# Writing the key mask's row straight into the key block, in a gated cross-attention and local-attention kernel

## The chip, the cores and the metric

One core of a Trainium2 chip runs the whole program in one launch. The metric is the device time of one execution in microseconds (us). The core has five engines that run their own instruction streams and wait for each other through semaphores: PE (TensorE, matrix products and transposes), DVE (VectorE), ACT (ScalarE), POOL (GpSimd) and SP (SyncE, here only DMA issue). A change below 0.2% can't be told from none.

## The reference, cut to what matters

The input x has 16 batches of 256 tokens, 128 wide; the context has 16 batches of 64 rows. Two layers follow each other: cross attention and local attention with a gated MLP, then cross attention and a mixture of experts.

```python
# layer 0 cross attention (16 heads of 8; 64 keys per batch)
scores = einsum('bhqd,bhkd->bhqk', Qh, Kh) / sqrt(DK)
scores = where(causal, scores, -inf)
scores = where(attention_mask != 0, scores, -inf)
attn = softmax(scores)
out = einsum('bhqk,bhkd->bhqd', attn, Vh) ... @ Wo.T
# layer 1 cross attention
energy = where(mask == 0, -1e10, einsum(Q, K) / scale)
x = softmax(energy) V ... @ Wfc.T + bfc

x = x + tanh(g_xattn[0]) * L0_xattn(layernorm(x), ctx, ctx, mask_BxS2_if1, ...)
x = x + tanh(g_ffn[0])   * L0_ffn(layernorm(x), ...)      # two layers of local attention + MLP
x = x + tanh(g_xattn[1]) * L1_xattn(layernorm(x), ctx, ctx, mask_BxS2_ik0, ...)
x = x + tanh(g_ffn[1])   * L1_ffn(layernorm(x), ...)      # 8 experts, top 2
```

## The kernel before, in words

The 4096 tokens are T = 32 tiles of 128, two tiles to a batch. The work is a software pipeline of stages that are written out by hand: setup, cross attention of layer 0 (starts at step 0), local attention and MLP twice, cross attention of layer 1 (starts at step 170), experts (step 205). In every step each engine issues, for each stage, the pieces of several tiles: tile s-1 is normalised, s-2 is projected, s-3 is scored, s-4 goes through the softmax, and so on. The order of the instructions on an engine is the order of the code in the functions `tensor`, `scalar`, `vector`, `gpsimd` and `sync` of each stage; nothing is reordered. A wait is a semaphore and a count.

A tile's scores of all 16 heads come from four matmuls into 1024 columns (lines 536 and 537). The queries are split in two rounded parts: `qhh` holds the upper part of the query and `qlm` the lower part of it in rows 0 to 63. The keys stand block-diagonal, head by head, in two blocks per batch, `khl` and `khm`, 1024 columns each. Rows 64 to 127 of `qlm` and `khm` carry the masks: row 64 of `qlm` is all ones, so row 64 of `khm` is a value added to every score of a key (the padding mask), and rows 65 to 127 hold the causal mask. These rows are filled by ACT once per layer (lines 612 and 615).

Row 64 of `khm` changes with the batch. Before the change it comes with the keys: a table `kTm` of 65 rows holds a copy of the keys' upper halves in rows 0 to 63 and the pad values in row 64, and POOL builds `khm` of a batch out of it in two multiplications of 65x512 (line 823), in the step in which the tile is even. In the step of the odd tile it builds `khl` of 128x512 twice from `kT`. To have `kTm`, ACT copies 64x1024 twice behind `kT` at the start (line 388); DVE writes row 64 in two instructions of 1x1024 for layer 0 at the start and again at the head of layer 1's stage (line 455, called from 429 and 673); for layer 1 POOL multiplies the keys by the mask in four pieces of 128x512 (line 473) and copies them to `kTm` in four pieces of 64x512 (line 475), one piece every third step from step 72 on, while the first MLP runs.

In a step of cross attention ACT issues in this order: `h` (622, the normalised tile), in layer 0 `y` (627), `eT` (633), `hT` (639), the exponential (643), `qhh` (653), `onT` (660), `od` (666). DVE issues the subtraction of the maximum `e` (679), the reciprocal, the update of x, `on`, the statistics of one or two tiles (712 to 722), the row maximum (727) and `qlm` (738 or 741), which reads `qhh`. POOL issues the inverse roots of these statistics (755 to 761), for which `h` waits, on even tiles the values' block (800, 803), and the key block.

Of the kernel before, what the change touches and what calls it, by code (L numbers as in the profile page):

```python
# [60 lines left out]
def constants():  # L61
# [13 lines left out]
    own_pad = own.copy()  # L75
    own_pad[HALF] = 1
    c32 = np.concatenate([np.eye(P, dtype=f), own, own_pad, half, iota, cos, sin, tri, causal], 1)
# [31 lines left out]
class Shared:  # L109


    def __init__(self, nc, a, out, ctx):
# [11 lines left out]
        self.own, self.own_pad = c32[:, o:o + XH // 2], c32[:, o + XH // 2:o + XH]  # L124
        o += XH
# [19 lines left out]
        self.kTm = sb("kTm", 2 * B * SC, F32R, HALF + 1)  # L145
# [127 lines left out]
class Setup(Phase):  # L273
# [3 lines left out]
    def __init__(self, g):  # L277
# [3 lines left out]
            self.s_bk, self.s_km, self.s_km0, self.s_mk, self.s_vp, self.s_ve, self.s_vq, self.s_v1, self.s_mr = (g.sem(f"c_{i}") for i in (  # L281
                "key", "val", "id", "tri", "row0", "row1", "mc", "g", "val1", "key1", "bq", "rest", "clear", "tanh", "c16", "k",
                "ks", "kl", "md", "bk", "km", "km0", "mk", "vp", "ve", "vq", "v1", "mr"))
# [24 lines left out]
    def sync(self, sp, l, s):  # L308
        g, a = self.g, self.g.a
        if s == -3:  # L310
            o = P + XH + 2 + E
# [113 lines left out]
    def vector(self, v, l, s):  # L425
        g = self.g
        if s == -3:
            v.wait_ge(self.s_row0, 16)
            self.pad_row(v, 0)
# [17 lines left out]
        if s == 6:  # L447
            v.wait_ge(self.s_row1, 16)
            v.tensor_scalar(g.mask1[:, :], self.maski[1][:, :], 0.0, None, ALU.not_equal).then_inc(self.s_mr, 1)

    def pad_row(self, v, l):

        row = slice(HALF, HALF + 1)
        for i in range(2):
            v.tensor_scalar(self.g.kTm[row, B * SC * i:B * SC * i + B * SC], self.g.mask1[row, :] if l else self.maski[0][row, :], 0.0,
                            -1e10 * XD ** 0.5 if l else PADDED, ALU.is_equal, ALU.mult).then_inc(self.s_mk, 1)

    def gpsimd(self, p, l, s):
# [25 lines left out]
class Cross(Phase):  # L484
# [5 lines left out]
    def __init__(self, g):  # L490
        super().__init__(g, "x")
        self.s_z, self.s_h, self.s_hc, self.s_q, self.s_qc, self.s_kb, self.s_cr, self.s_qr, self.s_vb, self.s_s, \
            self.s_e, self.s_t, self.s_tc, self.s_o, self.s_oc, self.s_w, self.s_up, self.s_sm, self.s_ot, self.s_on, \
            self.s_nt, self.s_nc, self.s_ln, self.s_ly, self.s_rs, self.s_hn, self.s_yn, self.s_xb = (g.sem(f"x_{i}") for i in (
                "z", "h", "hc", "q", "qc", "kb", "cr", "qr", "vb", "s", "e", "t", "tc", "o", "oc", "w", "up", "sm",
# [24 lines left out]
    def tensor(self, pe, l, s):  # L520
# [3 lines left out]
        if 0 <= n < T:  # L524
# [3 lines left out]
            pe.wait_ge(self.s_kb, k + 2 - k % 2)  # L528
            pe.wait_ge(self.s_cr, 4 * (l + 1))
# [76 lines left out]
    def scalar(self, act, l, s):  # L606
# [157 lines left out]
    def gpsimd(self, p, l, s):  # L764
# [42 lines left out]
        if 0 <= n < T:  # L807
            k, b = T * l + n, n // 2
            blk, keys, own, rows = ((self.khm, g.kTm, g.own_pad, HALF + 1), (self.khl, g.kT[l], g.own, P))[n % 2]
            after(p, self.s_s, T * l + 2 * b - 2)  # L810
            if n == 0:
                p.wait_ge(self.s_cr, 4 * (l + 1))
                p.wait_ge(self.setup.s_id, 16)
                p.wait_ge(self.setup.s_mk, 2 * l + 2)
                if l:
                    p.wait_ge(self.setup.s_km, 8)
                else:
                    p.wait_ge(self.setup.s_km0, 2)
# [797 lines left out]
```

## Time and profile before

| what | value |
|---|---|
| three runs | 1219.32, 1220.67, 1221.45 us, median 1220.67 |
| the profiled execution | 1219.32 us, span 1217.5 us, mean granted PE clock 0.976 |
| PE busy | 1124.1 us (92%) |
| PE weight loads | 959.9 us (79%) |
| DVE busy | 1021.5 us (84%) |
| ACT busy | 931.0 us (76%) |
| POOL busy | 873.4 us (72%) |
| HBM | 9.64 MB read, 2.10 MB written, 10 GB/s over the span |

A profile row gives the start and the duration in us, the engine, the line of the kernel, the operation, out<-in with their shapes, and in square brackets how long the engine was idle just before and what ended that. "x2" is two instructions merged into one row. Consecutive instructions of one engine overlap a little, so the distance from one start to the next is less than the duration. The stages lie at: cross attention of layer 0 from 12 to 165 us, layer 1's from 873 to 1025 us, the first MLP's own stretch from 450 to 510 us.

### The profile page before, as it was taken

To read this page: it belongs to the slowest core of one execution; us is meant where nothing else is said; L and a number is where in the kernel's file an instruction comes from. 1 tells how busy PE (TensorE), PEld (TensorE's weight loads), DVE (VectorE), ACT (ScalarE), POOL (GpSimd) and SP (SyncE) were. 2 spreads that over 40 slices of the span, in tenths; PEclk is the share of its full clock that TensorE was granted. 3 is DMA by queue.
4 is the path that set the end of the run, shared out by engine and by line. 5 is a ranking of instruction groups with operands and counts; after the bars stand their busy time and mean duration, and the time that the engine had idled before them with its cause. 6 is when DMAs were issued, how large, how long until landed. Compare 5 with 4: busy or idle time off the path is not lost.

```text
span 1217.5 us, 34280 instructions
## 1 busy us (share of the span) xinstructions
PE 1124.1 (92%) x11764; PEld 959.9 (79%) x11764; DVE 1021.5 (84%) x2363; ACT 931.0 (76%) x2523; POOL 873.4 (72%) x1148
## 2 busy tenths in 40 slices
PE   6899967999999989968999999989889998999997
PEld 4777745788888879956888888789767777999997
DVE  4899967999999948878999999768889895788887
ACT  4889845999999975648999999855578887666664
POOL 4799938999999954458999999823688882434332
PEclk9999988999999999998999999999989999999999
DMA  6000000000000002100012000001000000000000
GB/s 196 15 2 1 7 11 7 11 10 11 10 11 16 2 8 65 35 16 9 11 28 62 10 9 13 4 21 30 13 1 2 2 2 2 11 13 12 14 13 14
DMA packets 57291, 22.32 MB, mean 18 GB/s; under 512 B 45173, under 2 KB 55585, under 8 KB 57122
## 3 DMA queue, kind: packets, MB, share of 16 engines
q1 hardware_dynamic: 54354, 18.62, 6.2%
q8 instruction: 98, 1.61, 0.5%
q10 hardware_dynamic: 2768, 1.51, 0.4%
q14 instruction: 71, 0.58, 0.2%
HBM read 9.64 MB, written 2.10 MB: 10 GB/s over the span
## 4 chain that ended last, share of the span: by engine, by line
PE 69%; DVE 13%; issue 9%; ACT 6%; POOL 3%; DMA 1%; SPq 0%; DVEq 0%; ACTq 0%; POOLq 0%
PE m_ps_h L1415 7%; PE m_ps_y L1427 7%; PE a_ps_s L915 5%; DVE x_e L679 5%; PE a_ps_b L1007 5%; PE a_ps_t L1018 5%; PE a_ps_a L942 4%; PE a_ps_t L982 4%; PE a_ps_qk L899 4%; PE f_ps_y L1266 3%; PE f_ps_g L1277 3%; PE f_ps_a L1284 3%; PE a_ps_s L954 2%; PE a_ps_qk L900 2%; PE a_ps_qk L901 2%
## 5 line engine op out<-in xcount | busy, mean ns | idle before, releaser
L1070 ACT ACTIVATE a_e<-a_ps_s,a_stat 128x128 f32<-128x128 f32 x512 | 226.7, 477 | 4.4 <-DVE a_stat L1139 4.4
L1205 POOL TENSOR_TENSOR a_stat<-a_stat,small 128x16 f32<-128x16 f32 x64 | 186.9, 2920 | 5.3
L1195 POOL TENSOR_TENSOR a_e<-a_e,a_stat 128x1024 f32<-128x1024 f32 x64 | 121.2, 1893 | 8.4 <-DVE a_stat L1118 8.4
L1070 ACT ACTIVATION_READ_ACCUMULATOR a_e<-a_ps_s,a_stat 128x1 f32 x512 | 115.7, 226 | 0.0
L1313 ACT ACTIVATE f_gl<-f_ps_g,vec 128x128 f32<-128x128 f32 (+1 forms) x192 | 55.8, 361 | 58.8 <-PE f_ps_g L1277 58.8
L727 DVE TENSOR_REDUCE x_stat<-x_ps_s 128x16 f32<-128x1024 f32 x64 | 78.0, 1219 | 25.2 <-PE x_ps_s L537 24.9
L1415 PE MATMUL m_ps_h<-m_hT,w 128*128 128x128 f32 x768 | 94.9, 281 | 0.0
L1213 POOL TENSOR_TENSOR a_rot<-a_rot,a_stat 128x512 f32<-128x512 f32 x64 | 90.4, 1413 | 5.0
L1427 PE MATMUL m_ps_y<-w,m_up 128*128 128x128 f32 x768 | 91.1, 275 | 1.5 <-DVE m_yw L1462 1.5
L1415 PEld LDWEIGHTS m_ps_h<-m_hT,w 128*128 128x128 f32 x768 | 89.7, 194 | 0.0
L1427 PEld LDWEIGHTS m_ps_y<-w,m_up 128*128 128x128 f32 x768 | 88.3, 192 | 1.6 <-issue 1.6
L1135 DVE TENSOR_REDUCE a_stat<-a_ps_s 128x8 f32<-128x1024 f32 x64 | 78.3, 1224 | 13.4 <-PE a_ps_s L915 8.3
L1448 ACT ACTIVATE m_up<-m_ps_h 128x512 f32<-128x512 f32 x96 | 57.1, 598 | 42.4 <-PE m_ps_h L1415 42.4
L1207 POOL TENSOR_TENSOR a_rot<-a_rot 128x512 f32<-128x512 f32 x64 | 82.7, 1292 | 7.2 <-DVE a_rot L1093 7.2
L1091 DVE TENSOR_TENSOR a_rot<-a_ps_qk,a_rtab 128x512 f32<-128x512 f32 x128 | 87.0, 679 | 0.0
L1093 DVE TENSOR_TENSOR a_rot<-a_ps_qk,a_rtab 128x512 f32<-128x512 f32 x128 | 86.9, 679 | 0.0
L264 POOL TENSOR_SCALAR f_st<-f_st 128x1 f32<-128x1 f32 x64 | 16.0, 251 | 92.5 <-DVE f_st L259 92.4
L264 POOL TENSOR_SCALAR m_st<-m_st 128x1 f32<-128x1 f32 x32 | 7.2, 225 | 102.5 <-DVE m_st L259 102.5
L1128 DVE TENSOR_REDUCE a_stat<-a_sq 128x16 f32<-128x1024 f32 x64 | 77.8, 1216 | 1.2 <-ACT a_sq L1077 1.1
L915 PEld LDWEIGHTS a_ps_s<-a_kTr,a_qT 64*64 64x64 f32 x2048 | 55.9, 134 | 27.8 <-issue 27.8
L536 PE MATMUL x_ps_s<-x_khl,x_qhh 128*128 128x512 f32 x128 | 56.6, 442 | 22.4 <-DVE x_e L679 21.7
L679 DVE TENSOR_TENSOR x_e<-x_ps_s,x_stat 128x1024 f32<-128x1024 f32 x64 | 77.2, 1207 | 0.1
(184 smaller groups left out, 3699.1 us busy)
## 6 DMA issues: line engine op xcount, KB each, us to landing
a_h<-y SPq DMA_DIRECT2D x64, 32.0 KB
f_h<-y SPq DMA_DIRECT2D x64, 32.0 KB
out_dram<-x SPq DMA_DIRECT2D x32, 64.0 KB, 1.5
a_h<-y SPq DMA_DIRECT2D x64, 31.8 KB
f_h<-y SPq DMA_DIRECT2D x64, 31.8 KB
w<-in_L_ffn_w_dram SPq DMA_DIRECT2D x2, 768.0 KB, 5.7
x<-in_x_dram SPq DMA_DIRECT2D x1, 768.0 KB, 5.5
wqkv<-in_L_ffn_wqkv_dram SPq DMA_DIRECT2D x1, 768.0 KB, 5.8
```

The lines of the kernel that those rows point to most:

```text
L679: v.tensor_tensor(self.e[n % 2][:, :].rearrange("p (h k) -> p h k", k=SC), ps_s[:, :].rearrange("p (h k) -> p h k", k=SC), self.stat[n % 2 ...
L915: return pe.matmul(dst, self.qT[u][rows, P * pair + WIN * x:P * pair + WIN * x + WIN], ky, start=False, stop=(pair == LP - 1))
L1070: act.activation(self.e[n % 2][:, P * i:P * i + P], ps_s[:, P * i:P * i + P], ACT.Exp, bias=stat[:, 24 + i:25 + i], scale=stat[:, root:roo ...
L1091: v.tensor_tensor(out1, qk, cos_.unsqueeze(1).broadcast_to([P, LH, LD]), ALU.mult).then_inc(self.s_r, 1)
L1093: v.tensor_tensor(out2.rearrange("p h (o d) -> p h o d", o=2), swapped, sin_.rearrange("p (o d) -> p o d", o=2).unsqueeze(1).broadcast_to( ...
L1135: v.tensor_reduce(stat[:, 0:8], ps_s[:, :].rearrange("p (r k) -> p r k", k=P), AX_X, ALU.max, negate=True)\
L1195: p.tensor_tensor(e3, e3, self.stat[n % UNROLL][:, 16:24].unsqueeze(2).broadcast_to([P, 8, P]), ALU.mult)\
L1205: p.tensor_tensor(t[:, 48:64], t[:, 32:48], g.neg_half.broadcast_to([P, 16]), ALU.pow).then_inc(self.s_n, 1)
L1207: p.tensor_tensor(r, r, self.rot2[:, INNER:], ALU.add).then_inc(self.s_n, 1)
L1213: p.tensor_tensor(r, r, t[:, 56:64].unsqueeze(2).broadcast_to([P, LH, LD]), ALU.mult).then_inc(self.s_n, 1)
L1415: m = pe.matmul(self.ps_h[b][:, P * i:P * i + P], g.w1[:, P * c:P * c + P], self.hT[n % 2][:, :], start=True, stop=True)
L1427: m = pe.matmul(self.ps_y[:, D * e:D * e + D], self.up[n % 2][:, P * c:P * c + P], g.w2[:, D * c:D * c + D], start=(i == 0), stop=(i == w ...
```

## The change

`kTm` and the second table of heads `own_pad` go away. POOL builds `khm` (now 64 rows) from `kT` itself. The pad values are computed once per layer into a row of bf16 numbers, `padrow`: for layer 0 by POOL at the start, for layer 1 by DVE at step 6. In every step whose normalised tile is even, ACT copies the batch's 64 values of that row, repeated for 16 heads, into row 64 of `khm`: one ACTIVATE of 1x1024, put between `hT` and the exponential. PE waits for it (`s_pr`) before the scores. The eight POOL pieces in the first MLP become two multiplications of 128x1024, at steps 74 and 80. In row order:

```diff
@@ Setup.copy_k
         act.activation(self.g.kT[l][:, B * SC * i:B * SC * i + B * SC], self.ps_k[l][i][:, :], ACT.Identity,
                        bias=self.g.bk[:, i:i + 1] if l else 0.0).then_inc(self.s_ks, 1)
-        if not l:
-            act.activation(self.g.kTm[0:HALF, B * SC * i:B * SC * i + B * SC], self.ps_k[l][i][0:HALF, :], ACT.Copy)\
-                .then_inc(self.s_km0, 1)
@@ Setup.vector
         if s == -3:
-            v.wait_ge(self.s_row0, 16)
-            self.pad_row(v, 0)
             v.wait_ge(self.s_mc, 32)
...
         if s == 6:
             v.wait_ge(self.s_row1, 16)
             v.tensor_scalar(g.mask1[:, :], self.maski[1][:, :], 0.0, None, ALU.not_equal).then_inc(self.s_mr, 1)
-
-    def pad_row(self, v, l):
-
+            self.pad_row(v, 1)
+
+    def pad_row(self, p, l):
         row = slice(HALF, HALF + 1)
-        for i in range(2):
-            v.tensor_scalar(self.g.kTm[row, B * SC * i:B * SC * i + B * SC], self.g.mask1[row, :] if l else self.maski[0][row, :], 0.0,
-                            -1e10 * XD ** 0.5 if l else PADDED, ALU.is_equal, ALU.mult).then_inc(self.s_mk, 1)
+        p.tensor_scalar(self.g.padrow[l][row, :], self.maski[l][row, :], 0.0, -1e10 * XD ** 0.5 if l else PADDED,
+                        ALU.is_equal, ALU.mult).then_inc(self.s_mk, 1)
@@ Setup.gpsimd
+            p.wait_ge(self.s_row0, 16)
+            self.pad_row(p, 0)
+            p.wait_ge(self.s_mk, 1)
-        c, wait = divmod(s - 2 * T - 8, 3)
-        if 0 <= c < 8 and not wait:
...
-            if c < 4:
-                k = g.kT[1][:, at]
-                p.tensor_tensor(k, k, g.mask1[:, keys], ALU.mult).then_inc(self.s_km, 1)
...
-                p.tensor_copy(g.kTm[0:HALF, at], g.kT[1][0:HALF, at]).then_inc(self.s_km, 1)
+        if s in (2 * T + 10, 2 * T + 16):
...
+            k = g.kT[1][:, B * SC * i:B * SC * i + B * SC]
+            p.tensor_tensor(k, k, g.mask1[:, :], ALU.mult).then_inc(self.s_km, 1)
@@ Cross.tensor
             pe.wait_ge(self.s_kb, k + 2 - k % 2)
+            pe.wait_ge(self.s_pr, k // 2 + 1)
@@ Cross.scalar, behind hT
+        n = s - 1
+        if 0 <= n < T and n % 2 == 0:
+            k, b = T * l + n, n // 2
+            act.wait_ge(self.s_cr, 4 * (l + 1))
+            act.wait_ge(self.setup.s_mk, 1 + l)
+            after(act, self.s_s, k - 2)
+            act.activation(self.khm[b % 2][HALF:HALF + 1, :].rearrange("p (h k) -> p h k", k=SC),
+                           g.padrow[l][HALF:HALF + 1, SC * b:SC * b + SC].unsqueeze(1).broadcast_to([1, XH, SC]), ACT.Copy)\
+                .then_inc(self.s_pr, 1)
@@ Cross.vector
-        if s == -3 and l:
-            v.wait_ge(self.s_kb, T)
-            self.setup.pad_row(v, 1)
@@ Cross.gpsimd
-            blk, keys, own, rows = ((self.khm, g.kTm, g.own_pad, HALF + 1), (self.khl, g.kT[l], g.own, P))[n % 2]
+            blk, rows = ((self.khm, HALF), (self.khl, P))[n % 2]
...
-                p.wait_ge(self.setup.s_mk, 2 * l + 2)
                 if l:
-                    p.wait_ge(self.setup.s_km, 8)
+                    p.wait_ge(self.setup.s_km, 2)
                 else:
-                    p.wait_ge(self.setup.s_km0, 2)
+                    p.wait_ge(self.setup.s_ks, 2)
```

ACT in the middle of layer 0's cross attention, one step of an even normalised tile, before (the line numbers of the two kernels differ; a name's last digit is its buffer):

```order
L622 ACTIVATE x_h0<-x,x_st2 128x128 [waits x_h,x_rs]
L627 ACTIVATE y<-x,x_st2 128x128 [waits x_rs]
L633 ACTIVATE x_eT0<-x_ps_t0 128x1024 [waits x_o,x_t]
L639 ACTIVATE x_hT1<-x_ps_x0 128x128 [waits x_q,x_h]
L643 ACTIVATE x_e1<-x_e1 128x1024 [waits x_sm]
L653 ACTIVATE x_qhh1<-x_ps_q0 128x256 [waits x_s,x_q]
```

and the same step with the change:

```order
L615 ACTIVATE x_h0<-x,x_st2 128x128 [waits x_h,x_rs]
L620 ACTIVATE y<-x,x_st2 128x128 [waits x_rs]
L626 ACTIVATE x_eT0<-x_ps_t0 128x1024 [waits x_o,x_t]
L632 ACTIVATE x_hT1<-x_ps_x0 128x128 [waits x_q,x_h]
L639 ACTIVATE x_khm1<-padrow0 1x1024 [waits x_s,c_mk,x_cr]
L645 ACTIVATE x_e1<-x_e1 128x1024 [waits x_sm]
L655 ACTIVATE x_qhh1<-x_ps_q0 128x256 [waits x_s,x_q]
```

One instruction more stands ahead of the exponential and of `qhh`. In the step between, that of the odd tile, nothing is added.

ACT at the start of the program, from the second filling of masks to the second `h`, before (`kT` is the key table, `c_ps_a` and `c_ps_b` the products it is copied from):

```order
L615 ACTIVATE x_khm<-c 64x1024 x2
L385 ACTIVATE kT<-c_ps_a 128x1024 [waits c_k]
L388 ACTIVATE kTm<-c_ps_a 64x1024
L385 ACTIVATE kT<-c_ps_b 128x1024 [waits c_k]
L388 ACTIVATE kTm<-c_ps_b 64x1024
L622 ACTIVATE x_h<-x,x_st 128x128 [waits x_rs] x2
```

and with the change:

```order
L608 ACTIVATE x_khm<-c 64x1024 x2
L383 ACTIVATE kT<-c_ps_a 128x1024 [waits c_k]
L383 ACTIVATE kT<-c_ps_b 128x1024 [waits c_k]
L615 ACTIVATE x_h<-x,x_st 128x128 [waits x_rs]
L639 ACTIVATE x_khm<-padrow 1x1024 [waits c_mk,x_cr]
L615 ACTIVATE x_h<-x,x_st 128x128 [waits x_rs]
```

The two copies to `kTm` are gone, and the first row copy has moved in between the first and the second `h`.

## Rows read from the trace of the kernel before

**Rows 1.** The page: the chain that ended last, by engine.
```profile
PE 69%; DVE 13%; issue 9%; ACT 6%; POOL 3%; DMA 1%; SPq 0%; DVEq 0%; ACTq 0%; POOLq 0%
```
**Rows 2.** Windows: stretch, length; busy us (instructions) per engine; PE clock; DMA.
```profile
80.00:120.00 40.00, 38.66 (x375) 29.86 (x374) 39.38 (x97) 35.71 (x79) 36.52 (x75) 1.00 0.01 2
...
960.00:1000.00 40.00, 36.91 (x364) 29.76 (x367) 35.80 (x86) 34.64 (x77) 35.05 (x67) 1.00 0.01 2
```
**Rows 3.** Timeline, layer 0's cross attention: start, duration, engine, what, idle before.
```profile
89.10 0.41 DVE L741 TENSOR_TENSOR x_qlm<-x_ps_q,x_qhh 64x256 fp32r<-64x256 f32 x1
...
90.01 0.49 ACT L622 ACTIVATE x_h<-x,x_st 128x128 f32<-128x128 f32 x1 [0.56 <-POOL x_st L761]
...
92.07 0.23 POOL L755 TENSOR_SCALAR x_st<-x_st 128x2 f32<-128x2 f32 x1
...
93.75 0.48 ACT L622 ACTIVATE x_h<-x,x_st 128x128 f32<-128x128 f32 x1
...
95.58 1.06 ACT L643 ACTIVATE x_e<-x_e 128x1024 f32<-128x1024 f32 x1
...
96.54 0.38 ACT L653 ACTIVATE x_qhh<-x_ps_q 128x256 fp32r<-128x256 f32 x1
...
97.30 0.41 DVE L741 TENSOR_TENSOR x_qlm<-x_ps_q,x_qhh 64x256 fp32r<-64x256 f32 x1
```
**Rows 4.** Timeline, layer 1's cross attention, one step.
```profile
955.93 1.06 ACT L643 ACTIVATE x_e<-x_e 128x1024 f32<-128x1024 f32 x1
...
957.37 0.62 ACT L653 ACTIVATE x_qhh<-x_ps_q,small 128x128 fp32r<-128x128 f32 x2 [0.39 <-PE x_ps_q L549]
...
958.07 0.59 DVE L738 SCALAR_TENSOR_TENSOR x_qlm<-x_ps_q,small,x_qhh 64x128 fp32r<-64x128 f32 x2
```
**Rows 5.** Timeline, ACT and DVE: instructions of 1024 columns.
```profile
6.96 2.01 ACT L615 ACTIVATE x_khm<-c 64x1024 fp32r<-64x1024 f32 x2
...
863.65 1.31 DVE L455 TENSOR_SCALAR kTm<-mask 1x1024 fp32r<-1x1024 bf16 x2
```
**Rows 6.** Timeline, layer 0's cross attention, steps 9 and 31.
```profile
55.76 0.38 ACT L653 ACTIVATE x_qhh<-x_ps_q 128x256 fp32r<-128x256 f32 x1
...
56.45 0.41 DVE L741 TENSOR_TENSOR x_qlm<-x_ps_q,x_qhh 64x256 fp32r<-64x256 f32 x1
...
146.55 0.41 DVE L741 TENSOR_TENSOR x_qlm<-x_ps_q,x_qhh 64x256 fp32r<-64x256 f32 x1
```
**Rows 7.** Chain in order of time: start, us, what. Start, then steps 6 and 33.
```profile
12.36 0.92 ACT kTm L388
13.45 2.05 POOL x_khm L823 x2
...
898.86 0.59 DVE x_qlm L738 x2
...
1013.01 0.59 DVE x_qlm L738 x2
```
**Rows 8.** Timeline, DVE at the start.
```profile
15.18 0.18 DVE L714 BATCH_NORM_AGGREGATE x_st<-x_st 128x2 f32<-128x6 f32 x1
```
**Rows 9.** By line (ns min/median/max), timeline, page: the first MLP.
```profile
L473 POOL TENSOR_TENSOR kT<-kT,mask x4: 1148/1152/1156, 450.3 to 475.5; 128x512 fp32r<-128x512 f32 x4
...
L270 DVE TENSOR_SCALAR f_hn<-f_h,f_st x64: 332/346/1069, 435.6 to 870.6; 128x128 f32<-128x128 f32 x64
...
472.30 0.27 PE L1256 MATMUL f_ps_x<-c,f_hn 128*128 128x128 f32 x1
...
474.40 0.27 PE L1256 MATMUL f_ps_x<-c,f_hn 128*128 128x128 f32 x1
...
475.63 1.07 DVE L270 TENSOR_SCALAR f_hn<-f_h,f_st 128x128 f32<-128x128 f32 x1
...
479.12 0.27 PE L1256 MATMUL f_ps_x<-c,f_hn 128*128 128x128 f32 x1
...
L1195 POOL TENSOR_TENSOR a_e<-a_e,a_stat 128x1024 f32<-128x1024 f32 x64 | 121.2, 1893 | 8.4 <-DVE a_stat L1118 8.4
```

More of the change, by code:

```diff
@@ L74, in constants @@
     iota = np.broadcast_to(np.arange(E, dtype=f), (P, E))
-    own_pad = own.copy()
-    own_pad[HALF] = 1
-    c32 = np.concatenate([np.eye(P, dtype=f), own, own_pad, half, iota, cos, sin, tri, causal], 1)
+    c32 = np.concatenate([np.eye(P, dtype=f), own, half, iota, cos, sin, tri, causal], 1)
     x, q = p // WIN, p % WIN
@@ L123, in __init__ @@
         o, nt = P, UPS * 2 * LD
-        self.own, self.own_pad = c32[:, o:o + XH // 2], c32[:, o + XH // 2:o + XH]
-        o += XH
+        self.own = c32[:, o:o + XH // 2]
+        o += XH // 2
         self.halves = c32[:, o:o + 2]
@@ L144, in __init__ @@
         self.vall = [sb(f"vall{l}", B * D) for l in range(2)]
-        self.kTm = sb("kTm", 2 * B * SC, F32R, HALF + 1)
+        self.padrow = [sb(f"padrow{l}", B * SC, BF16) for l in range(2)]
         self.maskc = sb("maskc", B)
@@ L280, in __init__ @@
             self.s_bq, self.s_rest, self.s_clear, self.s_tanh, self.s_c16, self.s_k, self.s_ks, self.s_kl, self.s_md, \
-            self.s_bk, self.s_km, self.s_km0, self.s_mk, self.s_vp, self.s_ve, self.s_vq, self.s_v1, self.s_mr = (g.sem(f"c_{i}") for i in (
+            self.s_bk, self.s_km, self.s_mk, self.s_vp, self.s_ve, self.s_vq, self.s_v1, self.s_mr = (g.sem(f"c_{i}") for i in (
                 "key", "val", "id", "tri", "row0", "row1", "mc", "g", "val1", "key1", "bq", "rest", "clear", "tanh", "c16", "k",
-                "ks", "kl", "md", "bk", "km", "km0", "mk", "vp", "ve", "vq", "v1", "mr"))
+                "ks", "kl", "md", "bk", "km", "mk", "vp", "ve", "vq", "v1", "mr"))
         self.s_x = [g.sem(f"c_x{i}") for i in range(3)]
@@ L310, in sync @@
         if s == -3:
-            o = P + XH + 2 + E
+            o = P + XH // 2 + 2 + E
             o2 = o + 2 * UPS * 2 * LD
@@ L491, in __init__ @@
         super().__init__(g, "x")
-        self.s_z, self.s_h, self.s_hc, self.s_q, self.s_qc, self.s_kb, self.s_cr, self.s_qr, self.s_vb, self.s_s, \
+        self.s_z, self.s_h, self.s_hc, self.s_q, self.s_qc, self.s_kb, self.s_pr, self.s_cr, self.s_qr, self.s_vb, self.s_s, \
             self.s_e, self.s_t, self.s_tc, self.s_o, self.s_oc, self.s_w, self.s_up, self.s_sm, self.s_ot, self.s_on, \
             self.s_nt, self.s_nc, self.s_ln, self.s_ly, self.s_rs, self.s_hn, self.s_yn, self.s_xb = (g.sem(f"x_{i}") for i in (
-                "z", "h", "hc", "q", "qc", "kb", "cr", "qr", "vb", "s", "e", "t", "tc", "o", "oc", "w", "up", "sm",
+                "z", "h", "hc", "q", "qc", "kb", "pr", "cr", "qr", "vb", "s", "e", "t", "tc", "o", "oc", "w", "up", "sm",
                 "ot", "on", "nt", "nc", "ln", "ly", "rs", "hn", "yn", "xb"))
@@ L813, in gpsimd @@
                 p.wait_ge(self.setup.s_id, 16)
-                p.wait_ge(self.setup.s_mk, 2 * l + 2)
                 if l:
-                    p.wait_ge(self.setup.s_km, 8)
+                    p.wait_ge(self.setup.s_km, 2)
                 else:
-                    p.wait_ge(self.setup.s_km0, 2)
+                    p.wait_ge(self.setup.s_ks, 2)
             if n == 1 and not l:
                 p.wait_ge(self.setup.s_kl, 2)
-            src = keys[0:rows, :].rearrange("p (i n) -> p i n", i=2)[:, :, SC * b:SC * b + SC]
+            src = g.kT[l][0:rows, :].rearrange("p (i n) -> p i n", i=2)[:, :, SC * b:SC * b + SC]
             for i in range(2):
@@ L824, in gpsimd @@
                                     src[:, i, :].unsqueeze(1).broadcast_to([rows, XH // 2, SC]),
-                                    own[0:rows, :].unsqueeze(2).broadcast_to([rows, XH // 2, SC]), ALU.mult)
+                                    g.own[0:rows, :].unsqueeze(2).broadcast_to([rows, XH // 2, SC]), ALU.mult)
             m.then_inc(self.s_kb, 1)
```

8 lines of the change are left out of this document (4 added, 4 removed).

## The prediction

> **What bounds the kernel now.** I read the chain of waits first. The program ends on matrix work, 69% of the chain, with 13% on DVE and only 6% on ACT [rows 1]. The change puts its new work on ACT and only in the two cross-attention stages, so the sum over the program says little, and I went on to the windows of those stages. There four engines are nearly full at once: of 40 us in layer 0's stage DVE is busy 39.38, PE 38.66, POOL 36.52 and ACT 35.71; in layer 1's stage PE 36.91, DVE 35.80, POOL 35.05, ACT 34.64 [rows 2]. ACT is the emptiest of the four, but busy shares don't say whether its work lies on the loop that sets the step. So I read one step of each stage in order of time, asking what the wait ahead of `qlm` ends on.
>
> In layer 0 (two steps, one even tile and one odd) `qlm` stands at 89.10 and again, two steps on, at 97.30, so a pair of steps takes 8.20 us. ACT idles 0.56 us before one of its two `h`, waiting for POOL's roots [rows 3]. In layer 1 ACT's last wait before `qhh` is for the projection on PE, 0.39 us; `qhh` ends at 957.99 and `qlm` follows at 958.07: DVE takes up `qlm` the moment ACT is done [rows 4]. The step is 4.23 us: 27 steps from 898.86 to 1013.01 [rows 7]. Whatever ACT gets ahead of `qhh` beyond that 0.39 us is thus paid by the whole step.
>
> **The price of one row copy.** No ACTIVATE of one partition is in the trace. The nearest rows are the two fills of `khm` itself, 64x1024, 2.01 us for two [rows 5]: an instruction of 1.05 us alone, so the second starts 0.96 us behind the first. The exponential of 128 partitions takes 1.06 us and `qhh` follows it at 0.96 too [rows 3], so twice the partitions cost nothing and I take 0.96 us for one partition as well. Bounds: 0.90 (the copies to `kTm`, 0.92 us of the chain, the shortest of this width) [rows 7] and 1.06 if nothing overlaps [rows 3], plus something for three waits at its head.
>
> The Trainium skill prices an ACTIVATE at about 0.3 us plus 0.83 ns per element of a row (ScalarE: Activation LUTs, rules for kernel authors). By that the copy would be 1.15 us, an estimate, and the sum below about 5 us more (25 copies by 0.19). The rows show 1.05 to 1.06 us with a pitch of 0.96, and the rows decide.
>
> **Layer 1, per pair.** The copy is issued in every second step, ahead of the exponential, which moves from 955.93 to 956.89. `qhh` then starts at 956.89 + 0.96 = 957.85 and not 957.37: 0.48 us late, and with it `qlm`, `e` (queued behind it on DVE) and the next scores. The next step has no copy; ACT catches up in its own waits, but DVE and PE don't, since their loop was set in the first. So +0.48 us for each pair. Copies fall in steps 1 to 31. The first three lie where ACT is idle for PE (the start of the stage, with the second MLP's tail). The steady stretch is from step 6 to 33 [rows 7], so 13 copies: 13 x 0.48 = 6.2 us.
>
> **Layer 0, per pair.** Here ACT's wait for POOL belongs to a ring: `qlm` (89.10), then on DVE `e` and the statistics, POOL's roots (92.07), ACT's `h` (93.75, at once), `eT`, `hT`, exponential (95.58), `qhh` (96.54 to 96.92), `qlm`, which could start at 96.96 had the row maximum not held DVE until 97.30 [rows 3]. Once round takes 96.96 - 89.10 = 7.86 us for two steps, 0.34 less than the 8.20 that DVE and POOL need for their own work. The `h` of this ring is that of the even tile, where the copy comes: 7.86 + 0.96 = 8.82 us, and the ring becomes the bound. From step 9 to step 31 are 11 pairs: they took 146.55 - 56.45 = 90.1 us and will take 11 x 8.82 = 97.0, +6.9 [rows 6]. The copy of step 9 itself moves `qhh` from 55.76 to about 56.48, its end to 56.86 and `qlm` from 56.45 to 56.90: +0.45 [rows 6]. Together +7.4. The copies of steps 1, 3, 5 and 7 lie in the fill of the pipeline, where ACT waits for PE; 0 to 0.96 each, I take 0.35 in all.
>
> **What goes at the start.** The two copies to `kTm` are on the chain, the second with 0.92 us, and POOL's first key block starts at 13.45, after it [rows 7]. It can now start about 1.05 earlier. But what is next on POOL, the roots of the second tile, waits for DVE's statistics at 15.18 + 0.18 = 15.36 [rows 8], and DVE there is busy with other setup work. The stall is traded: I take -0.1, with bounds 0 and -1.8. DVE's two pad rows at the start become one on POOL, well ahead of its first key block at 13.45 [rows 7]; hidden. At step 6 DVE, in its full loop, gets one instruction of 1x1024: half of the 1.31 us of two [rows 5], +0.6 with the overlap. The two at the head of layer 1 (1.31 us, rows 5) run beside ACT's mask fills of 2 us, which hold the step anyway: 0, at best -1.3.
>
> **The first MLP.** PE bounds it, at 2.10 us a step (472.30 to 474.40). Each of the four multiplications (1.15 us) stretches a DVE `f_hn` from its median 0.35 to 1.07, and two steps then take 4.72 instead of 4.20: 0.5 lost, the rest absorbed [rows 9]. With 128x1024 an instruction takes about 2.0 us: 1.15 and the 0.85 by which 1024 columns (1.89) exceed a 512-column product (1.04, POOL's key block [rows 7]: two in 2.05). `f_hn` is then stretched by 0.72 + 0.85 = 1.57, and PE loses 0.5 + 0.85 = 1.35, twice: 2.7. Three of the four old pieces lie in PE's steady steps and cost 1.5; the four 64x512 copies have half the rows and no second input and are absorbed. Net +1.2, with bounds -1.5 (nothing stretches) and +3.
>
> The rows show the stretch: `f_hn`, started at 475.63 in the middle of the POOL piece, ends at 476.70, just after it. The Trainium skill says so too: DVE and GpSimd share a port pair that is an exclusive lock for the whole instruction, and the loser blocks fully (SBUF — State Buffer, two separate sides). By it fewer and longer POOL instructions cost DVE more at a time; if the two merely shared bandwidth, the two forms would cost alike and the term of 1.2 would be 0.
>
> PE's new wait `s_pr` is for a copy issued two steps before; hidden, as the scores come last after DVE's `e` in the loop above. POOL's 64 instead of 65 rows: 0, as with ACT's 64 and 128.
>
> **The sum.** 6.2 + 7.4 + 0.35 - 0.1 + 0.6 + 1.2 = 15.7 us. On the profiled execution's own time (1219.32, of which 1217.5 span and 1.8 around it) that gives 1235.0; that execution is the fastest of the three, 1.35 below the median of 1220.67, from which it would be 1236.4. I say 1235.5.
>
> Own range: with the pitch at 0.90, no loss in the MLP and the start fully gained it is 1235.5 - 1.5 - 2.7 - 1.7 = 1229.6; with 1.06 and the MLP at its upper bound 1235.5 + 2.5 + 1.8 = 1239.8, and a wait or two of 0.1 us more per copy makes 1242.
>
> **The rivals.**
> 1. *The copy hides in ACT's idle time.* For: ACT is busy 35.71 of 40 us [rows 2], 0.9 us per pair are free in layer 0 and 1.1 in layer 1, about a copy's size. Against: the free time lies before `h` and `qhh`, while the copy stands between them. It leaves +0.6 + 1.2 - 0.1: 1222.
> 2. *Faster: the copy hides and the stalls that are taken away were real.* The place is DVE and ACT at the heads of the two stages: 1.8 us of `kTm` copies on the chain and 1.3 us of pad rows, and the MLP's stretches with them (1.5). 1220 - 4.6 = 1215.5. It decides if the copy costs less than about 0.15 us a pair. Against: rows 8, and all that stands against rival 1.
> 3. *ACT is full and every copy is paid whole.* 32 x 0.96 = 30.7, and 1.7: about 1252. For: in layer 0 all four engines are near full. Against: in layer 1, 0.39 us of wait and the start's idle time must be used up first.
> 4. *One partition is cheap*, say half the price (0.48 us): then layer 1 pays 0 and layer 0 0.14 a pair; 1219.3 + 2 + 1.7 = 1223. Against: 64 and 128 partitions cost alike.
>
> **Chances.** Forecast 0.77, rival 1 0.05, rival 2 0.05, rival 3 0.08, rival 4 0.05. About 0.2% (2.4 us) is what a measurement can tell from none. Rival 2 and a little of 1 is faster or same; rivals 1 and 4 sit at the edge of same and slower. Faster 0.05, same 0.05, slower 0.90. The range reaches from 1228 to 1243: the forecast's own, a little wider at the lower end, leaving rivals 1 to 4 mostly out.
>
> **What would show it.** In the changed kernel: a row of 1x1024 on ACT with about 1.05 us, 32 times; the exponential directly behind it; in layer 0 pairs of steps of 8.8 us (`qlm` to `qlm`) and in layer 1 of 8.94, with the wait of `qhh` for PE gone in every second step and DVE idle before `qlm` there; an `f_hn` near 1.9 us at two places. It would be wrong if the pairs keep 8.20 and 8.46, if the copy is well under 0.9 us, or if the MLP's steps don't move. A granted clock at its lower level in the steady stretches, which now have longer gaps on PE (it was 1.00 in both windows [rows 2]), would make the time longer by more than any of these.

## The result: 1.8% slower, and where the 22 us lie

The changed kernel takes 1242.96 us (median of 4 runs, 1238.69 to 1245.41), the kernel before 1219.99 on the same chip (1217.83 to 1221.45). The ratio is 1.0179, 95% interval 1.0154 to 1.0204. The forecast was slower with 1235.5, range 1228 to 1243: the direction holds, and the median lies inside the range by 0.04 us, which is luck: of 21 executions of the changed kernel (1236.24 to 1245.41, median 1242.20) eight lie above 1243. The sum of 15.7 us is 6 to 7 us short. The profiled execution took 1241.28 us, span 1239.5, that is 22.0 us of span more than before.

The page's chain and the windows of the two stages, columns as in [rows 1, 2]:

```profile
PE 69%; issue 9%; ACT 8%; DVE 8%; POOL 4%; DMA 1%; SPq 1%; ACTq 0%; DVEq 0%; POOLq 0%
```

```profile
80.00:120.00 40.00, 35.65 (x350) 28.49 (x347) 36.45 (x92) 38.33 (x79) 34.57 (x72) 1.00 0.01 2
960.00:1000.00 40.00, 34.64 (x335) 26.88 (x328) 33.66 (x80) 36.59 (x77) 32.31 (x61) 1.00 0.01 2
```

ACT has become the fullest engine of both stages (35.71 to 38.33, 34.64 to 36.59) and PE, DVE and POOL have lost 2 to 3 us of 40: the loop now waits for ACT, as the rows below show. DVE went from 13% of the chain to 8%, ACT from 6% to 8%.

To see where the time went I took the start of the same DVE instruction in both traces (`qlm`, `e`, `f_hn` and others, tile by tile) and subtracted; the difference is how far the changed kernel lags at that point. What each stretch adds, in one execution of each kernel:

| stretch, by the clock of before | predicted | measured |
|---|---|---|
| start to `qlm` at 56 us | +1.3 | +2.1 |
| layer 0, 11 pairs of steps to 147 us | +6.9 | +6.4 |
| layer 0, the step behind (147 to 154) | 0 | +1.7 |
| layer 0's local stage, and its border to the MLP (to 457) | 0 | -1.1 |
| first MLP, 457 to 519 | +1.2 | +2.3 |
| second local stage, MLP, start of layer 1 (to 899) | 0 | +0.4 |
| layer 1, 13 pairs to 1009 | +6.2 | +9.0 |
| into the experts (to 1054) | 0 | +1.2 |
| sum, before rounding | 15.7 | 21.95 |

**Layer 1.** Before, `hT` stands 0.16 us ahead of the exponential at 955.93 [rows 4]:

```profile
955.77 0.27 ACT L639 ACTIVATE x_hT<-x_ps_x 128x128 f32<-128x128 f32 x1
```

Timeline of the changed kernel, one copy step, columns as in [rows 4]:

```profile
912.55 0.27 ACT L632 ACTIVATE x_hT<-x_ps_x 128x128 f32<-128x128 f32 x1
912.85 1.05 ACT L639 ACTIVATE x_khm<-padrow 1x1024 fp32r<-1x1024 bf16 x1
913.93 1.06 ACT L645 ACTIVATE x_e<-x_e 128x1024 f32<-128x1024 f32 x1
914.89 0.61 ACT L655 ACTIVATE x_qhh<-x_ps_q,small 128x128 fp32r<-128x128 f32 x2
...
915.53 0.60 DVE L737 SCALAR_TENSOR_TENSOR x_qlm<-x_ps_q,small,x_qhh 64x128 fp32r<-64x128 f32 x2 [0.60 <-ACT x_qhh L655]
```

The copy lasts the 1.05 us that were forecast. What was not forecast is its surroundings. Other neighbours on ACT overlap by about 0.1 us where nothing waits (the exponential of 1.06 us is followed 0.96 later). The copy overlaps neither side: `hT` of 0.27 us is followed after 0.30 and the copy after 1.08, though without the copy the exponential starts 0.16 behind `hT`. So the exponential moves by 0.30 + 1.08 - 0.16 = 1.22 us instead of 0.96. The wait of `qhh` for PE (0.39 in [rows 4]) is gone, `qhh` comes 0.96 behind the exponential, and DVE idles 0.60 before `qlm`, as the mechanism said.

**Layer 0.** The round of the ring (the chain of instructions that leads from one copy step's `qlm` to the next):

```profile
93.60 0.42 DVE L740 TENSOR_TENSOR x_qlm<-x_ps_q,x_qhh 64x256 fp32r<-64x256 f32 x1 [0.59 <-ACT x_qhh L655]
...
96.28 0.23 POOL L754 TENSOR_SCALAR x_st<-x_st 128x2 f32<-128x2 f32 x1 [0.64 <-POOL x_khl L821]
...
97.95 0.48 ACT L615 ACTIVATE x_h<-x,x_st 128x128 f32<-128x128 f32 x1
...
99.91 1.05 ACT L639 ACTIVATE x_khm<-padrow 1x1024 fp32r<-1x1024 bf16 x1
...
100.99 1.06 ACT L645 ACTIVATE x_e<-x_e 128x1024 f32<-128x1024 f32 x1
101.95 0.37 ACT L655 ACTIVATE x_qhh<-x_ps_q 128x256 fp32r<-128x256 f32 x1
...
102.35 0.42 DVE L740 TENSOR_TENSOR x_qlm<-x_ps_q,x_qhh 64x256 fp32r<-64x256 f32 x1 [0.58 <-ACT x_qhh L655]
```

A pair takes 102.35 - 93.60 = 8.75 us (forecast 8.82, before 8.20). Leg by leg: `qlm` to POOL's roots 2.68, where I had read 2.97 [rows 3]; roots to `h` 1.67, read as 1.68; `h` to exponential 3.04, where I had 1.83 + 0.96 = 2.79; exponential to `qlm` 1.36, read as 1.38. One leg was forecast 0.29 too long, one 0.25 too short: the pair came out nearly right by two errors that cancel.

**The step behind layer 0's loop.** DVE builds the local stage's tables (`a_rtab`), POOL the last key block. Before:

```profile
147.55 0.90 DVE L1108 TENSOR_TENSOR a_rtab<-c,scl 128x128 f32<-128x128 f32 x4 [0.59 <-issue]
148.54 2.04 POOL L823 TENSOR_TENSOR x_khl<-kT,c 128x512 fp32r<-128x512 f32 x2
```

and changed:

```profile
156.01 2.09 POOL L821 TENSOR_TENSOR x_khl<-kT,c 128x512 fp32r<-128x512 f32 x2
156.32 2.34 DVE L1106 TENSOR_TENSOR a_rtab<-c,scl 128x128 f32<-128x128 f32 x4 [0.86 <-issue]
```

The two had stood one after the other; delayed by 8 us but not by the same amount, they now meet, and DVE's four instructions take 2.34 us for 0.90. That is 1.44 of the 1.7; the rest is the idle time before them, 0.86 for 0.59. Where the two don't meet (experiments 1, 4 and 7) the four take 0.90 again.

### The profile page after: what moved, and what is told of

The parts are those of the page before. It is cut to its first block, busy times and chain, and to the rows that moved or that the text cites. A ratio compares the mean times of both kernels' runs of the same rounds, so it can differ in the third digit from the quotient of the medians.

```text
span 1239.5 us, 34394 instructions
## 1 busy us (share of the span) xinstructions
PE 1128.8 (91%) x11764; PEld 961.5 (78%) x11764; DVE 1022.4 (82%) x2360; ACT 961.8 (78%) x2553; POOL 873.5 (70%) x1143
## 3 DMA queue, kind: packets, MB, share of 16 engines
q10 hardware_dynamic: 2768, 1.51, 0.4%
## 4 chain that ended last, share of the span: by engine, by line
PE 69%; issue 9%; ACT 8%; DVE 8%; POOL 4%; DMA 1%; SPq 1%; ACTq 0%; DVEq 0%; POOLq 0%
PE m_ps_h L1413 7%; PE m_ps_y L1425 7%; PE a_ps_s L913 5%; PE a_ps_b L1005 5%; PE a_ps_t L1016 5%; PE a_ps_t L980 4%; PE a_ps_a L940 4%; PE a_ps_qk L897 4%; DVE x_e L678 3%; PE f_ps_y L1264 3%; PE f_ps_g L1275 3%; PE f_ps_a L1282 2%; PE a_ps_s L952 2%; ACT x_khm L639 2%; PE a_ps_qk L898 2%
## 5 line engine op out<-in xcount | busy, mean ns | idle before, releaser
L262 POOL TENSOR_SCALAR f_st<-f_st 128x1 f32<-128x1 f32 x64 | 15.5, 243 | 95.9 <-DVE f_st L257 95.7
L573 PE MATMUL x_ps_t<-c,x_e 128*128 128x128 f32 x512 | 71.9, 285 | 9.4 <-ACT x_e L645 9.4
```

## The experiments

Ratios are to the kernel before, which ran beside each (medians 1218.5 to 1219.4); the changed kernel (1243) did not. Four kernels with the changed kernel's loops (2, 3, 5 and 8) measured 1236.8 to 1241.7, so a difference of a few us against 1243 says nothing by itself, and the loops are read from the traces. "Pairs" are two steps of layer 0 and of layer 1; before 8.19 and 8.46, changed 8.77 and 9.15 (means over 11 and 13 pairs, from the starts of `e`).

**1. Are the copies the cost?** Only the first two batches of each layer are copied; the later ones keep a stale padding row, so the output is wrong.

```diff
-        if 0 <= n < T and n % 2 == 0:
+        if 0 <= n < 4 and n % 2 == 0:
```

> The row is copied only for the first two batches of each layer; the other 28 copies are left out, so the later batches are scored with a stale padding mask. Everything else is as in the changed kernel (about 1243 us against 1220). Theory A (the prediction): the copies cost 0.48 us a pair in layer 1 and the ring's excess in layer 0, 13.6 us together; without them about 1229. Theory B (from the trace after): a copy takes 1.21 us of ACT, since it overlaps neither neighbour, and is worth 8.9 us in layer 1 (pairs back from 9.14 to 8.46) and 6 in layer 0 (8.75 to 8.20), so about 1227.5, and layer 1's 13 pairs give back 9 rather than 6. Rival C: part of the loss in the loops isn't the copy but the wait of PE for it or POOL's other source; then less than 10 us come back and pairs stay above 8.5.

Measured: 1222.85 us, ratio 1.003 (1.0015 to 1.0045); pairs 8.18 and 8.46. The 28 copies are worth 20 us, theory B's 15.5 and more. In the two profiled executions the loops give back 15.4 (8.9 in layer 1, 6.5 in layer 0) and the step behind layer 0's 1.2, since the collision is gone (+0.5 there for +1.7); the other 3.5 lie at the start (1.6) and at the stages' borders. Theory A's 13.6 and rival C fall.

**2. Is it the waits at the copy's head?** Two of three are made once per layer.

```diff
-            act.wait_ge(self.s_cr, 4 * (l + 1))
-            act.wait_ge(self.setup.s_mk, 1 + l)
+            if n == 0:
+                act.wait_ge(self.s_cr, 4 * (l + 1))
+                act.wait_ge(self.setup.s_mk, 1 + l)
```

> Two of the three semaphore waits at the head of the copy (for the mask fills and for the padding row) are made only once per layer. Theory B1: the 0.25 us by which the copy moves the exponential beyond its pitch of 0.96 is the waits' price; with one wait left about 0.17 us a copy come back, 25 times: -4 us against the changed kernel, pairs of 9.0 in layer 1. Theory B2: the copy doesn't overlap its neighbours for another reason (the first wait alone breaks it, or the shape): within 1 us of the changed kernel.

Measured: 1241.67 us, 1.0184 (1.0143 to 1.0226); pairs 8.78 and 9.15, unchanged, and the same 0.30 and 1.08 around the copy. These two waits cost nothing; the third was left in.

**3. Is it the bf16 source?**

```diff
-        self.padrow = [sb(f"padrow{l}", B * SC, BF16) for l in range(2)]
+        self.padrow = [sb(f"padrow{l}", B * SC, F32) for l in range(2)]
```

> The padding row is held as f32 instead of bf16. Theory B: the copy's duration goes by its 1024 columns; 1.05 us as before and the same time within 1 us. Rival: reading bf16 and writing fp32r costs the gap of 0.29 us ahead of the copy or part of the 1.05; then the copy moves the exponential by 0.96 to 1.05 only and 3 to 6 us come back. The one row written by POOL at the start stays slow (3.6 us) either way.

Measured: 1236.76 us, 1.0148 (1.0123 to 1.0173). By the time alone the rival would win. But the pairs are 8.78 and 9.15, the copy 1.05 with 0.30 and 1.08 around it: the source's type changes nothing in the loops. The gain lies at the stages' borders, where the granted clock (the share of its full clock at which PE is allowed to run) differs. Windows of the start of the experts (columns as in [rows 2]), of the changed kernel

```profile
1040.00:1050.00 10.00, 7.60 (x66) 6.20 (x67) 3.20 (x15) 5.51 (x11) 1.58 (x4) 0.79 0.00 0
```

and of the one with the f32 row:

```profile
1040.00:1050.00 10.00, 8.46 (x78) 7.36 (x79) 3.49 (x20) 7.03 (x17) 1.63 (x4) 1.00 0.01 2
```

One runs part of that stretch at the lower level of 1.2 GHz, the other doesn't. Into the experts the changed kernel adds 1.2 us to its lag, this one takes 1.3 off; between 883 and 899 us +0.8 against -1.4; from 164 to 255 us +0.2 against -1.5. At the second of these borders the clock between 900 and 920 us is 0.91 against 1.00, at the third between 160 and 215 us 0.75 against 0.84. The three make 6.4 us, with no loop at another pace; the two profiled executions differ by 5.8 in all, the medians by 6.2. Whether the row's type has a part in how the clock falls at the borders wasn't tried.

**4. Another place for the copy:** behind `od`, at the end of ACT's step.

> The copy is moved from between hT and the exponential to the end of ACT's step, behind qhh and od. Theory A and B: what costs is that the copy stands between h and qhh; behind qhh it lies in ACT's wait for POOL's roots (0.56 us in layer 0) and for PE, so the loops lose only what exceeds these waits: layer 1 pairs back to about 8.5 to 8.7 (-6 us or more), layer 0 8.4 to 8.75 (-0 to -4), in all 6 to 11 us faster than the changed kernel, 1232 to 1237. Rival D: ACT is simply full, the place makes no difference: 1243. Rival E: the later row makes PE's scores late (they wait for it): slower than 1243.

Measured: 1235.07 us, 1.0139 (1.0112 to 1.0165), inside the 1232 to 1237 of theories A and B, but with pairs of 8.74 and 8.86, where layer 1 was forecast at 8.5 to 8.7. Rivals D and E fall. The timeline of layer 1:

```profile
921.97 0.39 ACT L659 ACTIVATE x_od<-x_ps_o 128x256 f32<-128x256 f32 x1
922.39 1.05 ACT L666 ACTIVATE x_khm<-padrow 1x1024 fp32r<-1x1024 bf16 x1
923.47 0.49 ACT L615 ACTIVATE x_h<-x,x_st 128x128 f32<-128x128 f32 x1
```

In layer 1 0.29 us a pair come back, in layer 0 only 0.04: there the next `h` is in the ring as well, and the 0.42 and 1.08 around the copy show the missing overlap again. So neither place in ACT's order is free. The loops give back 4.1 us of the 8; the collision behind layer 0, which is gone (`a_rtab` 0.90, +0.5), gives 1.3, and the rest lies at the start and the borders.

**5. Is it the repeated access?** The copy reads 1024 contiguous values, of other batches, so the output is wrong.

```diff
-                           g.padrow[l][HALF:HALF + 1, SC * b:SC * b + SC].unsqueeze(1).broadcast_to([1, XH, SC]), ACT.Copy)\
+                           g.padrow[l][HALF:HALF + 1, :], ACT.Copy)\
```

> The copy reads the padding row as it lies, 1x1024 contiguous values, instead of 64 values repeated 16 times; the row in khm is then wrong for the scores (other batches' values), its size and place in the order are the same. Theory H: the repeated, three-dimensional access costs the 0.13 us of gap ahead of the copy and the lack of overlap behind it; with plain access the exponential moves by 0.96 (not 1.21) and layer 1's pairs fall from 9.14 to 8.9. Theory I: the lack of overlap comes from the change between 128 partitions and 1, not from the access; 9.14 stays, and the time within 1 us but for the clock.

Measured: 1238.90 us, 1.0163 (1.0141 to 1.0184); pairs 8.78 and 9.15.

```profile
910.97 0.27 ACT L632 ACTIVATE x_hT<-x_ps_x 128x128 f32<-128x128 f32 x1
911.26 1.06 ACT L639 ACTIVATE x_khm<-padrow 1x1024 fp32r<-1x1024 bf16 x1
912.34 1.06 ACT L644 ACTIVATE x_e<-x_e 128x1024 f32<-128x1024 f32 x1
```

0.29 and 1.08 again: theory H falls. The time is 4 us below 1243 and not within the 1 us of theory I, but none of it is in the pairs.

**6. Does the price follow the columns?** 512 instead of 1024 (`XH // 2` heads); the other heads keep stale values, so the output is wrong.

> The row copy of the changed kernel with 512 columns instead of 1024 (8 of the 16 heads; the others keep stale padding values). Theory B: the price of a copy is a gap of 0.13 us plus its whole duration and 0.03, so with about 0.55 us of duration the exponential moves by 0.7 instead of 1.21; layer 1's slack of 0.52 covers most of it: pairs of 8.6 to 8.7 there and 8.2 to 8.4 in layer 0; about 12 us less than the changed kernel. Rival P: a fixed part of 0.5 us or more in each copy that doesn't shrink with the columns; pairs stay above 8.8 and 8.5.

Measured: 1231.77 us, 1.0103 (1.0084 to 1.0121); pairs 8.35 and 8.72.

```profile
910.76 0.27 ACT L632 ACTIVATE x_hT<-x_ps_x 128x128 f32<-128x128 f32 x1
911.06 0.63 ACT L639 ACTIVATE x_khm<-padrow 1x512 fp32r<-1x512 bf16 x1
911.71 1.06 ACT L645 ACTIVATE x_e<-x_e 128x1024 f32<-128x1024 f32 x1
```

The exponential moves by 0.30 + 0.65 - 0.16 = 0.79 us. With 1.22 for 1024 columns that is 0.84 ns a column and 0.36 us fixed. Less the 0.48 of slack that the forecast had found, 0.79 gives +0.31 a pair in layer 1 (measured +0.26) and 1.22 gives +0.74 (measured +0.69): the slack was right to 0.05, the price of the copy was not. Layer 0's ring without a copy is 7.86 - 0.29 = 7.57 us (the 0.29 of the leg above); 7.57 + 0.79 = 8.36 and 7.57 + 1.22 = 8.79, against 8.35 and 8.77 measured. Rival P falls: the fixed part is under 0.5. The Trainium skill (ScalarE: Activation LUTs, rules for kernel authors) budgets about 0.3 us plus 0.83 ns per element for an ACTIVATE whose bias is read through a pointer. The runs agree with the slope; its 1.15 us, an estimate, is 0.10 above the copy's own 1.05, and that it comes nearer to the 1.22 than my 0.96 did is chance, as what was missing is the overlap with the neighbours.

**7. The row written by a DMA** from the third batch of layer 0 on, out of a row held as f32; ACT writes the first two.

```diff
+            sp.dma_start(self.khm[b % 2][HALF:HALF + 1, :].bitcast(F32).rearrange("p (h k) -> p h k", k=SC),
+                         g.padrow[l][HALF:HALF + 1, SC * b:SC * b + SC].unsqueeze(1).broadcast_to([1, XH, SC])).then_inc(self.s_pd[b % 2], 16)
```

> Nothing is left out: from the third batch of layer 0 on, row 64 of khm is written by a DMA that SP issues in the same step, out of an f32 padding row; ACT copies only the first two batches of layer 0. Theory B (all of the loss in the loops is ACT's time between hT and the exponential): pairs return to 8.46 and 8.20 us and the time to that of the kernel with two copies a layer, within 2 us of its 1222.9, so 20 us under the changed kernel. Rival F: the DMA lands later than PE wants it (it has two steps, 8 us) or holds up the other transfers on SP's queue: 1226 to 1240.

Measured: 1221.42 us, 1.0026 (1.0013 to 1.0039); pairs 8.20 and 8.45. The DMAs land 1.7 us after their issue (median of 30) and nobody waits for them. All of the loss in the loops is ACT's time: theory B holds, rival F falls. What remained open was the 2 to 3 us above the kernel before.

**8. The first MLP in four pieces of 128x512**, as the kernel before has them, without the copies behind.

> The two multiplications of 128x1024 in the first MLP become four of 128x512, one every third step, as before the change, without the four copies to kTm. Theory A (the prediction's 1.2 us, exclusive port): the MLP's stretch loses about 2.2 us fewer than in the changed kernel, where it lost 2.2 against before (offset of f_hn from 457 to 515 us from +2.2 to +0.7 or less). Theory G: the loss in that stretch comes from the earlier arrival of steps, not from the two long pieces; then nothing changes. The time of the whole can move by another 2 to 3 us with the granted clock at the stages' ends, so the stretch is the measure.

Measured: 1239.12 us, 1.0174 (1.0152 to 1.0196). The stretch from 457 to 519 us still loses 2.4. Theory A's reason for this term falls: the long pieces aren't the cost. In the changed kernel the waits from 485 to 520 us (total, times, longest) and SP's issue of the third load (start, us) read

```profile
DVE f_hn L268 <- POOL f_st L264: 3.4, 13, 0.3
DVE f_st L255 <- DMA f_h<-y: 2.6, 6, 0.7
```

```profile
513.99 1.51 SPq L834 DMA_DIRECT2D f_h<-y  x1
```

DVE waits for a DMA, six times and up to 0.7 us; before, no such wait is there:

```profile
DVE f_hn L270 <- POOL f_st L266: 0.4, 2, 0.3
```

and the same issue is shorter:

```profile
503.72 1.15 SPq L836 DMA_DIRECT2D f_h<-y  x1
```

**9. POOL in the MLP as before**, copies of 64x512 into an unread tile included, on the kernel of 7.

> The kernel with the row by DMA, but POOL does in the first MLP what it did before the change: four multiplications of 128x512 and four copies of 64x512, one every third step (the copies go to a tile that nobody reads). The first MLP (f_hn from 457 to 515 us) loses 2.2 us in the changed kernel, 2.2 with the row by DMA and 2.4 with four pieces and no copies, nearly all of it behind the pieces, where pairs of steps take 4.4 us instead of 4.2 and DVE's statistics wait for the DMA of f_h. Theory K (the copies of 0.60 us shift POOL and DVE so that the loop stays at PE's 2.11 us a step): more work makes it faster, the stretch returns to within 0.4 of before. Theory L (the slow rhythm has another cause, such as where the tiles lie in memory or the last long piece): the stretch stays at +2.

Measured: 1221.48 us, 1.0026 (1.0011 to 1.0041); the stretch loses 2.4 again, and SP's third load takes 1.51 to 1.53. Theory K falls, L stands.

**10. The third load issued by ACT**, on the kernel of 7.

> The kernel with the row by DMA; in both MLPs the third load of every odd tile (one row, 0.2 KB, whose issue takes SP 1.5 us of 4.4) is issued by ACT at the end of its step instead of by SP. Theory M (SP's issuing is what holds the first MLP at 4.4 us a pair: its instructions stand back to back there): SP needs under 3 us a pair, the wait of DVE's statistics for the DMA goes and the stretch from 457 to 515 us comes back to +0.5 or less. Rival N (the latency of the DMA or the ring through POOL is the bound, or ACT is held by its issue): +2 or more.

Measured: 1220.58 us, 1.0018 (1.0005 to 1.0031); the stretch loses 2.2. With the third load gone from SP its first takes longer:

```profile
498.97 1.47 SPq L843 DMA_DIRECT2D f_h<-y  x1
500.48 0.59 SPq L844 DMA_DIRECT2D f_h<-y  x1
```

A pair of tiles still takes SP 4.41 us, though it issues one load fewer. Theory M falls: it isn't the number of issues on SP that sets the pace. Rival N had +2 or more, but none of its reasons was tried alone. The DMA queue's row for 490 to 510 us (packets, MB, share of 16 engines' time) points at the transfers, before

```profile
q1 hardware_dynamic: 2763, 0.63, 14.5%
```

and changed:

```profile
q1 hardware_dynamic: 2642, 0.60, 15.5%
```

20 us x 16 x 14.5% / 2763 is 16.8 ns a packet, now 18.8. The transfers, their sizes and the place of their source `y` are the same; what had changed was where they go. Taking `own_pad` out (8 columns of 4 bytes) moves all that is allocated behind the constants; in the built programs `f_h` began at byte 166208 of a partition, a multiple of 64, and begins at 162080, 32 bytes past one.

**11. The 32 bytes given back**, on the kernel of 7, whose tiles then stand where they stood before the change.

```diff
         self.c16 = sb("c16", a["c16"].shape[1], BF16)
+        sb("spare", 8)
```

> The kernel with the row by DMA, and one unused tile of 8 f32 columns (32 bytes) behind the constants. Taking the 8 columns of own_pad out of the constants moved every tile behind them by 32 bytes, so that the DMA targets f_h begin at an odd multiple of 32 bytes instead of a multiple of 64; the spare tile moves them back to where they stood before the change. In all kernels without own_pad the packets of f_h<-y take longer and the first MLP gets its tiles at 4.4 us a pair instead of 4.1 to 4.2, whatever POOL does and whoever issues them. Theory Q (the 32 bytes): DVE's wait for the DMA of f_h goes and the loss between 457 and 515 us falls from +2.2 to about +0.3 (the two long multiplications' stretches alone); the whole about 2 us under the kernel without the spare tile (1221.4), 1219 to 1220, level with the kernel before. Rival R (the place of a tile makes no difference, the slow rhythm comes from somewhere else): +2.2 stays, 1221 to 1222.

Measured: 1218.68 us against 1218.49 for the kernel before, ratio 1.0000 (0.9988 to 1.0013). The stretch from 457 to 519 loses nothing (-0.4), and the queue is as it was:

```profile
499.53 0.60 SPq L845 DMA_DIRECT2D f_h<-y  x1
500.17 1.15 SPq L847 DMA_DIRECT2D f_h<-y  x1
```

```profile
q1 hardware_dynamic: 2828, 0.65, 15.2%
```

17.2 ns a packet, and no wait of DVE for the DMA. In the kernel of 7 it was 18.7:

```profile
q1 hardware_dynamic: 2721, 0.62, 15.9%
```

Theory Q holds and rival R falls: on this base the 32 bytes are worth 2 to 3 us. The medians differ by 1221.42 - 1218.68 = 2.7, across two chips; over the kernel before beside each it is 2.1 against 0.2, and in the stretch +2.2 against -0.4. The spare tile moves all that is allocated behind the constants, not `f_h` alone; the waits and the packets tie the loss to its loads, but no run moved it by itself. This version draws level with the kernel before and does not beat it. The Trainium skill (DMA: Bandwidth & Descriptors, how a descriptor splits into AXI transactions) lets a descriptor's transaction read only from a 256-byte boundary, so that a start behind one costs extra beats. By it nothing changes here, since the source `y` lies ahead of the constants and did not move; the runs show a difference, which points at the destination.

**12. Kernel of 7, four pieces in the MLP, and layer 0's padding row on DVE.**

> Nothing is left out: the row by DMA as above, the masked keys in four pieces in the MLP, and layer 0's padding row computed by DVE at the start instead of POOL. Theory B: loops as before the change, the MLP no worse than before, the start no later, and one 128-partition multiplication chain less for POOL: 1217 to 1220, the same as before the change within 0.2%, perhaps faster. Rival F: as above, slower by what the DMA costs.

Measured: 1221.63 us, 1.0023 (1.0012 to 1.0033), no better than 7 and outside theory B's 1217 to 1220. Layer 0's row on DVE instead of POOL brings nothing: at the third `qlm` the changed kernel had lost only 0.02. This one's profiled execution (1225.54) lies 3.2 us behind at that point, with a clock of 0.50 between 30 and 36 us against 0.75 before and 0.96 in the kernel of 7. Those of 4, 6 and 10 lie 3.1 to 3.3 behind there, with 0.50 or 0.51: at this point executions differ by 4 us.

## Why the prediction was right, and where its sum fell short

The direction and the mechanism were right; the time came into the range only just, and by luck. The range's own sum with the pitch at 1.06 ended at 1239.8, and only the allowance for waits, which experiment 2 shows to cost nothing, took it to 1242.

- *What bounds the stages, and that the copy between `hT` and `qhh` is paid by the whole step.* Right, by experiments 1 and 7: without ACT's copies the pairs are 8.2 and 8.45 again. Rivals 1 and 4 (hidden, cheap) and 2 (faster) fall with it. Rival 3 (everything is paid, 1252) too: 20 us for 28 copies, where it has 27 by its own price.
- *The price of one copy, 0.96 us.* The step that failed. I took the pitch of two equal fills, at 64 partitions; between instructions of 128 partitions the copy has no overlap with either neighbour and costs 1.22. The bound of "1.06 if nothing overlaps" forgot the side ahead: `hT` and the exponential overlap without it.
- *Layer 1, 13 x 0.48 = 6.2.* Mechanism right, the slack right, the price above: 13 x 0.69 = 9.0. This is the largest miss, 2.8 us.
- *Layer 0, +7.4.* 6.4 for the 11 pairs and 0.7 for the copy before them, forecast 6.9 and 0.45, with two errors in the ring that cancel: the first tile's statistics were done at 91.62 in the trace of before, and POOL began the roots at 92.07 [rows 3] because it came late from the key block:

```profile
89.93 2.04 POOL L823 TENSOR_TENSOR x_khl<-kT,c 128x512 fp32r<-128x512 f32 x2
...
91.44 0.18 DVE L714 BATCH_NORM_AGGREGATE x_st<-x_st 128x2 f32<-128x6 f32 x1
```

  When the ring slows down, that delay goes. A ring is to be added up from what each step needs, not from when each happened.
- *What comes after the loop.* Missing in the sum: +1.7 where `a_rtab` and POOL's key block meet. I had asked for the MLP what POOL's multiplications do to DVE, but not which pairs of them the shift would bring together.
- *Start, fill, step 6.* -0.1 was +0.02 in the profiled execution; but others with the same start, of experiments 6 and 8, have +3.3 and -0.9 there, so this term isn't shown to be right; fill 0.57 for 0.35; the pad row at step 6 0.83 for 0.6.
- *The first MLP, +1.2.* Measured +2.3, for none of the reasons given. The stretched `f_hn` are there (1.18 and 1.97 us long, where about 1.9 was forecast twice), but in experiment 11 the stretch with two long pieces takes 0.4 less than before with the eight short ones; the loss was the DMA's. The step that failed here is one that the sum lacks: the change takes 8 columns out of the table of constants, and the forecast has no term for the tiles that this moves.
- *The clock.* The windows of the loops stayed at 1.00. The borders moved the lag by -1.3 to +1.2 us each. The forecast had named only the steady stretches.

Open: why the copy overlaps nothing. Two of its three waits, the source's type and its access are excluded. That it has one partition, or lies at partition 64, remains; a copy with 64 partitions in that place wasn't tried.

## What to carry to other kernels

Price an instruction by what its neighbours do around it: the distance between the starts of the two instructions it comes between, with it and without it, and not by its length less an overlap seen elsewhere. A change that alters the size of any tile moves all tiles behind it; compare their addresses before and after, those of the targets of DMAs with short rows above all. Here 256-byte rows were slower at 32 bytes past a multiple of 64 than at one; no other place was tried. When a kernel's time differs by a few us and its steady loops don't, look at the granted clock at the stages' borders before crediting the edit.

## What the hardware showed that I had not expected

- A row of 1x1024 from int32 to bf16 takes POOL 3.64 us and DVE 0.68:

```profile
7.16 3.64 POOL L447 TENSOR_SCALAR padrow<-c_maski 1x1024 bf16<-1x1024 int32 x1 [5.70 <-DMA c_maski<-in_mask_BxS_if_dram]
...
45.38 0.68 DVE L447 TENSOR_SCALAR padrow<-c_maski 1x1024 bf16<-1x1024 int32 x1
```

- An ACTIVATE of one partition, at partition 64, stands alone between instructions of 128 (0.03 us of gap on both sides instead of 0.1 us of overlap).
- With DMA targets 32 bytes off a multiple of 64 a packet of the loads with 256-byte rows takes 18.7 to 18.8 ns instead of 16.8 to 17.2, and this program 2 to 3 us more.
- Four DVE instructions of 128x128 take 2.34 us instead of 0.90 beside two POOL multiplications of 128x512.
